# Largest weight sum over partitions: a DRAM round trip and one VectorE maximum per two pieces, in place of a GpSimd partition operation per piece

**Profiler page.** How to read it: one execution, slowest core, us unless ns; L and a number is a source line. 1 busy time by engine, 2 the same in 40 slices (tenths; PEclk the granted TensorE clock), 3 DMA queues, 4 the chain that set the end, 5 groups by cost and what they waited for, 6 DMA issues and landing times.

```text
span 3202.5 us, 39334 instructions
## 1 busy us (share of the span) xinstructions
PE 2713.3 (85%) x12288; PEld 1205.1 (38%) x12288; DVE 1948.6 (61%) x4203; ACT 1795.5 (56%) x3650; POOL 1264.6 (39%) x2148
## 2 busy tenths in 40 slices
PE   0411424599999999999999999999999999999998
PEld 0100101244444444444444444444444444444443
DVE  1112222566767766666677766667677666666775
ACT  2202222466666666666666666666666666666665
POOL 1212222444444444444444444444444444444443
PEclk9865667899999999999999999999999999999999
DMA  2110000100101010101010101001010101010100
GB/s 105 40 33 20 27 0 14 33 21 14 39 0 52 0 52 0 52 0 52 0 52 0 46 7 27 26 13 39 0 52 0 52 0 52 0 52 0 52 0 26
DMA packets 41793, 84.29 MB, mean 26 GB/s; under 512 B 4896, under 2 KB 4896, under 8 KB 41760
## 3 DMA queue, kind: packets, MB, share of 16 engines
q1 hardware_dynamic: 41760, 83.92, 8.5%
HBM read 50.35 MB, written 33.55 MB: 26 GB/s over the span
## 4 chain that ended last, share of the span: by engine, by line
issue 36%; POOL 34%; DVE 22%; ACT 3%; DMA 3%; POOLq 1%; DVEq 0%; PE 0%; SPq 0%; ACTq 0%
POOL resid L455 14%; POOL coef_turned L439 9%; DVE group_stats L327 9%; DVE stats L319 8%; DVE stats_turned L323 4%; POOL coef_turned L442 4%; POOL group_stats L437 4%; DMA resid<-x_t 3%; POOL stage L455 1%; ACT normed L252 1%; ACT w_hi L234 1%; POOL w_hi L470 1%; DVE gated L303 1%; ACT n_hi L259 0%; ACT banks L247 0%
## 5 line engine op out<-in xcount | busy, mean ns | idle before, releaser
L198 PE MATMUL banks<-n_hi,w_hi 128*128 128x512 f16 x4096 | 1571.9, 384 | 482.3 <-DVE n_lo L339 385.2
L198 PE MATMUL banks<-n_lo,w_hi 128*128 128x512 f16 x4096 | 1570.6, 383 | 0.0
L198 PE MATMUL banks<-n_hi,w_lo 128*128 128x512 f16 x4096 | 1569.5, 383 | 0.0
L252 ACT ACTIVATE normed<-resid,coef 128x128 f32<-128x128 f32 x2048 | 863.9, 495 | 1080.4 <-DVE coef L333 1080.4
L198 PEld LDWEIGHTS banks<-n_hi,w_hi 128*128 128x128 f16 x4096 | 403.8, 99 | 1013.1 <-DVE n_lo L339 430.1
L455 POOL TENSOR_TENSOR resid<-resid,gated 128x512 f32<-128x512 f32 x384 | 489.1, 1274 | 345.3 <-DVE gated L310 345.3
L198 PEld LDWEIGHTS banks<-n_hi,w_lo 128*128 128x128 f16 x4096 | 404.7, 99 | 495.4 <-issue 21.1
L198 PEld LDWEIGHTS banks<-n_lo,w_hi 128*128 128x128 f16 x4096 | 404.2, 99 | 481.5 <-issue 15.9
L319 DVE BATCH_NORM_STATS2 stats<-resid 128x6 f32<-128x256 f32 x1024 | 386.9, 422 | 239.4 <-POOL resid L455 201.8
L437 POOL TENSOR_TENSOR group_stats<-group_stats,eps 128x1 f32<-128x1 f32 x512 | 116.2, 227 | 889.9 <-DVE group_stats L327 888.4
L339 DVE SCALAR_TENSOR_TENSOR n_lo<-normed,n_hi 128x512 f16<-128x512 f32 x512 | 347.2, 678 | 162.6 <-ACT n_hi L259 161.6
(11 more groups left out here) (27 smaller groups left out, 297.3 us busy)
## 6 DMA issues: line engine op xcount, KB each, us to landing
resid<-x_t SPq DMA_DIRECT2D x128, 256.0 KB, 2.9
out_t<-stage SPq DMA_DIRECT2D x128, 256.0 KB, 3.1
w_hi<-w_t SPq DMA_DIRECT2D x12, 512.0 KB, 3.4
w_lo<-w_t SPq DMA_DIRECT2D x12, 512.0 KB, 3.4
stage<-w_t SPq DMA_DIRECT2D x8, 512.0 KB, 3.3
bias<-b_t SPq DMA_DIRECT2D x1, 16.0 KB, 7.3
threshold<-thr_t SPq DMA_DIRECT2D x1, 2.0 KB, 7.5
```

Of the source, the lines that this page charges most:

```text
L198: last = nc.tensor.matmul(banks[:, e, :], w[:, layer, e, k * P:(k + 1) * P], n[:, layer % 2, k, :], start=(k == 0 and w is w_hi and n is n ...
L252: last = nc.scalar.activation(of_sample(normed[:, k, :], s), of_sample(resid[:, k, :], s), ACT.Identity, scale=coef[:, k % 2, 0, s:s + 1], ...
```

**Starting point.**

| what | us |
|---|---|
| median of 3 runs | 3195.68 |
| span of the profiled execution (all that the profile gives of its own time) | 3202.5 |
| PE busy in it | 2713.3 (85%) |
| DVE busy | 1948.6 (61%) |
| ACT busy | 1795.5 (56%) |
| POOL busy | 1264.6 (39%) |

**Task.**

```python
gate = jax.nn.sigmoid(jnp.einsum('bcnd,ed->bcne', coeffs, W) + b)   # coeffs = _gn(x)
gated = coeffs * gate
return jnp.where(jnp.abs(gated) < threshold, jnp.float32(0.0), gated)
...
x = x + _L0_conv_ref(_gn(x), L0_conv_W, L0_conv_b, L0_conv_threshold)   # likewise L1, L2, L3
```

**Change tried.**

- The maximum over partitions leaves POOL, and so does the limit. For every two pieces (a pair j), SP writes two columns of `w_sum` (128 partitions x 2 values, 8 bytes a partition) to DRAM, waits for it, and reads all 256 values back into every partition (`share_sums`, `sums_all`). DVE takes the maximum along its row and then does limit, reciprocal and power of two, each once for two pieces (`scale_pair`).
- ACT issues the first ten weight loads at its start, in place of SP; SP issues the other 22 between the round trips.
- `AHEAD` falls from 5 to 2, so 10 pieces are prepared ahead of the layers and 22 in them. In the prologue pair j is scaled at iteration k = 2j + 2 and piece q finished at k = q + 3. In the layers, the sums are taken two pieces ahead of the scale, and the pair is scaled at the first of its two steps.
- For layer 3's pieces `sum_piece` waits on `w_ready` as well, since its scratch output lies over older landings.

```diff
-AHEAD = 5
+AHEAD = 2
...
+        sums_all = sb("sums_all", [P, P, 2], F32)
...
+        sums_out = sem("sums_out")
+        sums_in = sem("sums_in")
...
+        def first_piece(layer):
+            return (layer + 1) * tiles + AHEAD
+
+        def step_of(layer, q):
+
+            last_two = layer == LAYERS - 2 and q >= pieces - 2
+            return q - first_piece(layer) + 1 + (2 if last_two else 0)
+
+        def pieces_at(layer, s):
+            end = min(first_piece(layer) + tiles, pieces)
+            return [q for q in range(first_piece(layer), end) if step_of(layer, q) == s]
+
+        def sums_at(layer, s):
+
+            if layer == LAYERS - 2 and s == 5:
+                return [pieces - 2, pieces - 1]
+            q = first_piece(layer) + 2 + s
+            return [q] if s < tiles and q < (pieces if layer < LAYERS - 2 else pieces - 2) else []
...
+            def share_sums(j):
+
+                layer, e = divmod(2 * j, tiles)
+                sp.wait_ge(w_summed, 2 * j + 2)
+                sp.dma_start(sums_dram[j], w_sum[:, layer, e:e + 2]).then_inc(sums_out, 16)
+                if j >= 1:
+                    sp.wait_ge(w_max_ready, j)
+                sp.wait_ge(sums_out, 16 * (j + 1))
+                sp.dma_start(sums_all[:],
+                             sums_dram[j].unsqueeze(0).to_broadcast([P, P, 2])).then_inc(sums_in, 16)
...
             for k in range(chunks):
                 load_x(0, k)
-                load_w(k)
-                if k == GROUP:
-                    sp.dma_start(bias[:], b_dram).then_inc(params, 16)
-                    sp.dma_start(threshold[:], thr_dram).then_inc(params, 16)
-            for q in range(tiles, pieces):
-                load_w(q)
+            sp.dma_start(bias[:], b_dram).then_inc(params, 16)
+            sp.dma_start(threshold[:], thr_dram).then_inc(params, 16)
+            loaded = len(landings)
+            for j in range(pieces // 2):
+                share_sums(j)
+                while loaded < pieces and before(loaded) <= (2 * j if j == pieces // 2 - 2 else 2 * j - 2):
+                    load_w(loaded)
+                    loaded += 1
...
-
+                if layer == LAYERS - 1:
+
+                    act.wait_ge(w_ready, q - e + e // 2 * 2 - 3)
...
-                    if first and s < tiles and piece0 + s < pieces:
-                        sum_piece(piece0 + s)
-
+                    if first:
+                        for q in sums_at(layer, s):
+                            sum_piece(q)
+
...
+            for q in range(len(landings)):
+                act.dma_start(stage_piece(q), w_dram[q // tiles, q % tiles]).then_inc(w_loaded[landing(q)], 16)
+            sum_piece(0)
             for k in range(chunks):
-                if k == 0:
-                    sum_piece(0)
                 sum_piece(k + 1)
                 normalise(k, k)
                 high_part(k, k, 0)
-            for q in range(chunks + 1, chunks + AHEAD):
+            for q in range(chunks + 1, chunks + AHEAD + 2):
                 sum_piece(q)
...
-            def scale_piece(q):
-
-                layer, e = divmod(q, tiles)
-                col = slice(e, e + 1)
-                dve.wait_ge(w_limited, q + 1)
-                nc.vector.reciprocal(w_inv[:, layer, col], w_max[:, layer, col]).then_inc(w_inverted, 1)
-                dve.wait_ge(w_inverted, q + 1)
-                nc.vector.tensor_scalar(w_scale[:, layer, col].bitcast(U32), w_inv[:, layer, col].bitcast(U32),
+            def scale_pair(j):
+
+                layer, e = divmod(2 * j, tiles)
+                cols = slice(e, e + 2)
+                dve.wait_ge(sums_in, 16 * (j + 1))
+                nc.vector.tensor_reduce(w_max[:, layer, cols], sums_all[:].rearrange("p r c -> p c r"),
+                                        axis=mybir.AxisListType.X, op=ALU.max).then_inc(w_max_ready, 1)
+                dve.wait_ge(w_max_ready, j + 1)
+                nc.vector.tensor_scalar(w_max[:, layer, cols], w_max[:, layer, cols], 1.0 / W_SUM_LIMIT,
+                                        W_SUM_FLOOR, ALU.mult, ALU.max).then_inc(w_limited, 1)
+                dve.wait_ge(w_limited, j + 1)
+                nc.vector.reciprocal(w_inv[:, layer, cols], w_max[:, layer, cols]).then_inc(w_inverted, 1)
+                dve.wait_ge(w_inverted, j + 1)
+                nc.vector.tensor_scalar(w_scale[:, layer, cols].bitcast(U32), w_inv[:, layer, cols].bitcast(U32),
                                         0x7F800000, None, ALU.bitwise_and).then_inc(w_scaled, 1)
...
-                    if first and 1 <= s <= tiles and piece0 + s - 1 < pieces:
-                        scale_piece(piece0 + s - 1)
+                    if first:
+                        for q in pieces_at(layer, s):
+                            if q % 2 == 0:
+                                scale_pair(q // 2)
                     if k >= 0 and more:
                         low_part(to_norm + k, k, (layer + 1) % 2)
-                    if first and 2 <= s <= tiles + 1 and piece0 + s - 2 < pieces:
-                        low_piece(piece0 + s - 2)
+                    if first:
+                        for q in pieces_at(layer, s - 1):
+                            low_piece(q)
                 if first and not last_layer:
...
-                if 0 <= k < chunks:
-                    scale_piece(k)
-                if k > 0:
-                    low_piece(k - 1)
-            layer_scales(0)
-            for q in range(chunks, chunks + AHEAD):
-                scale_piece(q)
-                if q > chunks:
-                    low_piece(q - 1)
-            low_piece(chunks + AHEAD - 1)
+                if k >= 2 and k % 2 == 0:
+                    scale_pair((k - 2) // 2)
+                if k >= 3:
+                    low_piece(k - 3)
+            for q in range(chunks - 2, chunks + AHEAD):
+                if q == chunks:
+                    layer_scales(0)
+                if q % 2 == 0 and q >= chunks:
+                    scale_pair(q // 2)
+                low_piece(q)
...
-            def limit_piece(q):
-                layer, e = divmod(q, tiles)
-                col = slice(e, e + 1)
-                pool.wait_ge(w_summed, q + 1)
-                nc.gpsimd.partition_all_reduce(w_max[:, layer, col], w_sum[:, layer, col], P,
-                                               bass.bass_isa.ReduceOp.max).then_inc(w_max_ready, 1)
-                pool.wait_ge(w_max_ready, q + 1)
-                nc.gpsimd.tensor_scalar(w_max[:, layer, col], w_max[:, layer, col], 1.0 / W_SUM_LIMIT,
-                                        W_SUM_FLOOR, ALU.mult, ALU.max).then_inc(w_limited, 1)
-
             def split_piece(q):
                 layer, e = divmod(q, tiles)
-                pool.wait_ge(w_scaled, q + 1)
+                pool.wait_ge(w_scaled, q // 2 + 1)
                 nc.gpsimd.tensor_scalar(w_hi[:, layer, e, :], stage_piece(q), w_scale[:, layer, e:e + 1], 1.0,
                                         ALU.mult, ALU.mult).then_inc(w_hi_ready, 1)
...
-                    if first and 1 <= s <= tiles and piece0 + s - 1 < pieces:
-                        limit_piece(piece0 + s - 1)
                     if c >= 0 and more:
                         coefficients(to_norm + c, c)
                     if s < tiles:
                         add(blk, layer, s, first)
-                    if first and 1 <= s <= tiles and piece0 + s - 1 < pieces:
-                        split_piece(piece0 + s - 1)
+                    if first:
+                        for q in pieces_at(layer, s):
+                            split_piece(q)
 
```

More of the change, by code:

```diff
@@ L38, with build @@
 GROUP = 4
-AHEAD = 5
+AHEAD = 2
 TURN = 32
-def build(nc, x_dram, w_dram, b_dram, thr_dram, out_dram):
+def build(nc, x_dram, w_dram, b_dram, thr_dram, sums_dram, out_dram):
     blocks, chunks = x_dram.shape[0], x_dram.shape[1]
@@ L263, in finish @@
                 to_norm = first_tile(blk, layer) + tiles
-                piece0 = (layer + 1) * tiles + AHEAD
                 if first:
@@ L489, in _ @@
                 coefficients(k, k)
-                limit_piece(k)
-                split_piece(k)
-            limit_piece(chunks)
-            for q in range(chunks, chunks + AHEAD):
-                if q + 1 < chunks + AHEAD:
-                    limit_piece(q + 1)
+                if k >= 2:
+                    split_piece(k - 2)
+            for q in range(chunks - 2, chunks + AHEAD):
                 split_piece(q)
@@ L530 @@
             for name, a in arrays.items()]
+    sums = nc.dram_tensor("w_sums", (LAYERS * chunks // 2, P, 2), F32, kind="Internal").ap()
     out = nc.dram_tensor("out_t", (blocks, chunks, P, ROWS), F32, kind="ExternalOutput").ap()
-    build(nc, *args, out)
+    build(nc, *args, sums, out)
     r = run_bass_kernel_spmd(nc, [arrays], core_ids=[0])
```

**Predicted.** POOL's partition operation was taken to bound the first block. Layer 0's gate at 60 us plus 171 us of layers put layer 3's gate at 231 instead of 618, 387 us off the 3195.7 us median: 2809 us, between 2774 and 2848.

**Effect.** Run time went down by 11.8%.

The changed kernel takes 2821.18 us (median of 4 runs, 2820.63 to 2822.28), against 3196.72 us for the kernel before beside it: a ratio of 0.8819 [0.8807, 0.8832], 375.5 us less. The forecast was 2809 us, between 2774 and 2848.

What follows compares the result with a forecast made beforehand.

Steps and rivals of the forecast that it cites:

- What binds, and where the gain lies: First block: POOL's partition operation binds it, 418.8 us of standstill for 32 pieces; the later 2584.5 us stay unchanged.
- Layer 0's first gate: End of the prologue: the gate comes at 60 us, between 54 and 74, against 154.41.
- the first pair's round trip: Prologue: first sums written at about 9 us and back between 16 and 29 us, taken as 19.
- Layers 0 to 2: First block: three layers of 57.3, 57.3 and 54.1 us, plus two waits of about 1 us in layer 3's sums.
- A step with a pair: Layers of the first block: near 6.4 us from statistics to statistics, with 0.9 us for the pair's small operations.
- The start: Start of each first-block layer: sums of the first two steps lengthen the ACT-bound stretch, 2.1 us a layer.
- The new waits: DVE's maximum waiting for returned sums: no cost while a round trip, put at 7 us, stays under 9 us.
- The offset: Whole run: the profiled execution's span lies 6.8 us over the median of the runs, so that was taken off.
- New work wholly covered: First-block layers run at PE's pace of 42.8 us: 436 us saved, 2760 us; chance 0.08.
- A round trip longer than its cover: Each of 16 pairs is late by 7 us: 112 us lost, 2921 us; chance 0.07.
- the slower rival: Round trips cost what the partition operation did: 41 us each, 512 us lost, 3321 us; chance 0.02.
- The clock rival: TensorE's clock stays at its lower level in the first block: 95 us lost, 2904 us; chance 0.03.

Runs made afterwards that it cites:

- c: The changed kernel with fewer loads issued ahead of the first write of sums, the rest behind it; 2812.31 us.
- i: The changed kernel with the edits of c and d, five input loads ahead of the first write and weight loads held to three pieces ahead; 2806.95 us.
- d: The changed kernel with a pair's scale moved, in the layers, from behind keep to in front of the statistics of the same step; 2813.69 us.
- e: The changed kernel with each pair's sums sent out to DRAM and back twice, one trip after the other; 2884.41 us.
- h: The kernel before, unchanged, run once more for a second profile; span 3198.6 us.

**Why the prediction was right.**

**What binds, and where the gain lies: right.** The standstill of POOL was 13.0 to 13.1 us an operation in every kernel that had it, and first gates moved with the number of operations (32, 16 and 0: 619, 399 and 238 us). The rest of the program did not move by more than its own scatter.

**Layer 0's first gate: 60 forecast, 68.5 measured, within its bounds.** The step that failed is the first pair's round trip. I took 7 us for its two transfers, near the quiet row, "since the rush has half drained by then"; they took 17.3, and TENSOR_REDUCE started at 26.97 rather than at 19. The write was issued at 9.64, near the forecast 9, but the rush did not drain before some 20 us. In c and i, with fewer loads ahead, the same two transfers took 13.6 and 10.0 us. The iterations were well sized: maxima start at 26.97, 35.5 and 45.0, that is 4.3 and 4.75 us a piece against 5.0. An ACT_TABLE_LOAD of 1.28 us in front of the first gate was missing from the sum, and the 2.7 us for PE's slow start are more than the row gives, 13 x (0.385 - 0.215) = 2.2.

**Layers 0 to 2: 171 forecast, 169.6 measured, with errors against each other, which is luck.** A step without a pair was right in size (5.47 and 5.45), though low_piece now holds POOL's add (2.24 us at 81.15, against 1.26 elsewhere) and not the coefficients. A step with a pair was sized at 6.4 and took 7.66: the pair was put at 0.9 us of DVE's own work, and L394 alone was held for 1.23 us beside POOL's add. d shows that this is a matter of place, since the pair costs 6.46 - 5.45 = 1.0 us there. Layer 0 can be laid out whole, against the same layer of the second block in this trace (steps of 4.37), between these two gates:

```profile
280.18 0.75 ACT L277 ACTIVATE banks<-banks,bias,z_scale 128x512 f32<-128x512 f32 x1 [1.64 <-PE banks L233]
...
322.75 0.75 ACT L277 ACTIVATE banks<-banks,bias,z_scale 128x512 f32<-128x512 f32 x1 [1.64 <-PE banks L233]
```

That is 42.6 us. The six steps from 77.97 to 116.71, three of them with a pair, take 38.74 - 6 x 4.37 = 12.5 us more, where the forecast's terms for them are 6 x 1.11 + 3 x 0.9 = 9.4. The start, with two sums and the first pair, was to cost 2.1 + 0.9 = 3.0 and cost 0.9, because ACT binds there and the pair hides beside it: the first statistics come at 72.98 - 68.46 = 4.5 us instead of 4.3, the next after 5.0 instead of 4.4. The end was to cost 2.1 and cost 1.5. So 14.9 us instead of 14.5. Layer 1 took 2.7 us more than layer 0. In two of its steps ACT waits for a low_piece before it can take a sum of layer 3, the wait that the forecast put at "about 1 us, twice":

```profile
152.82 1.06 ACT L271 ACTIVATE w_hi<-w_hi 128x1024 f16<-128x1024 f32 x1 [2.12 <-DVE w_lo L400]
```

The step around it, from the statistics at 148.45 to those at 155.25, takes 6.80 us instead of 5.45, and the other one (ACT waits 2.13 us at 167.27) 6.79. Layer 2 took 52.1 us where 54.1 was forecast; its start was oversized like that of layer 0.

**The new waits: right.** In the layers no TENSOR_REDUCE waited, with a trip of 3.1 + 4.7 = 7.8 us in the median against 7 forecast. The 9 us of cover in the forecast are less than most pairs have: from the issue of the write to the maximum the trace has 10.9 to 20.2 us for ten of the 11 pairs in the layers. The last pair has the least, 226.10 - 217.85 = 8.3:

```profile
217.85 0.33 SPq L191 DMA_DIRECT2D w_sums<-w_sum  x1
...
226.10 0.41 DVE L386 TENSOR_REDUCE w_max<-sums_all 128x2 f32<-128x256 f32 x1
```

In d and i, where that maximum comes earlier in its step, it waited 1.4 and 1.8 us. e agrees: if the cover were 9 everywhere, two trips of 15.6 would cost 6.6 us for each of the 11 pairs in the layers, 73 us, where the three layers lost 43.

**The offset: the second term that failed.** I took 6.8 us off because the profiled execution lay that much above the median. The span of h is 3198.6 with the same first block, so 4.6 of the 6.8 were scatter of the later blocks; where the rest came from is open, and the offset does not carry over to another kernel. The profiled execution after has a span 0.7 us under its median. Of the 12.5 us by which 2821.2 misses 2808.7, about 7 are the later gate (238.05 against 231) and 7.5 the offset; what follows the gate gave 2.0 back.

**The rivals.** New work wholly covered fell: a layer takes 52 to 60 us and not 42.8. A round trip longer than its cover happened three times, all in the prologue, and only the first of them cost more than 3 us; for the layers it fell, and with it the slower rival, whose trips would have had to take 33 us. So did the rule of the Trainium skill, "GPSIMD Engine Reference", section "Engine selection", that gives a reduction over partitions to GpSimd: for 256 numbers, a trip of 7.8 us beside other work and 0.41 us on DVE beat 13.0 us of standstill on POOL. The clock rival fell too: the granted clock was 0.91, 0.89 and 0.97 in the three layers, and so near the upper level of 2.4 GHz. The window of the second, with the lowest of them:

```profile
126.00:186.00 60.00, 47.01 (x194) 19.38 (x193) 48.93 (x90) 35.71 (x73) 32.40 (x40) 0.89 0.19 36
```

**The first round trip and the fixed cost.** Quiet trips measured 3.1 and 4.7 us. The Trainium skill, "DMA: Bandwidth & Descriptors", section "Anatomy of one DMA", has about 2 us of fixed cost, for a DMA issued from GpSimd; ours leave from SP. The fastest write here, 2.7 us, comes near it, but by that rule the first maximum would have started at 14 us, and the row has 26.97. The loads under way decided, as the 7.5 us of the small threshold load had hinted.

**What to carry to other kernels.**

An operation that shows 0.4 us of its own and several us of idle time marked "issue" on both sides is to be priced with that idle time, and counted by calls: two columns in one call halved it here, and a path without the call removed it. When something waits for a small transfer, the bulk loads under way with it should be cut to what is needed first. And an instruction that a busy neighbour holds up was helped here by moving it to a freer place in the order, and hardly by making it smaller.

**What the runs showed of the hardware.**

- Beside POOL's add, an instruction of DVE could be held until the add had ended. A 128x2 instruction that takes 0.17 us alone took 1.23 beside POOL's add; in a 128x1 form it took 0.15, and the next instruction, 0.68 us elsewhere, took 1.62. The Trainium skill, "GPSIMD Engine Reference", section "Specifications", has the two engines share their way to SBUF, with contention for some forms of DVE's instructions; the trace agrees that it depends on the form, and adds that where the small form slips by, the next instruction is held in its place.
- A write of 1 KB landed after 13.3 us behind the first loads, after 12.4 us with all loads issued by one engine, and after 3.1 us in the median of 16; in the change, c and i the first one landed only as the loads ran dry.
- The blocks behind the first took 2578 to 2593 us in kernels and executions whose instructions there are the same, each block 169.2 to 171.6. The kernels with POOL's partition operation in the changed order were at the upper end. Why is open.
